# Summing the last unit in batch-sized scans, and the sixth and seventh pair by unit

## What was changed

The left-over decay is scanned unit by unit (two scans of 516 elements, each from an initial 1.0) instead of over the pair, and VectorE's order in the first stage is rearranged. Pair 6 joins the pairs whose base is stored plainly; the sums of pairs 5 and 6 are scanned and added in DRAM by unit. The last unit's result takes no separate addition: ahead of time VectorE writes the step differences of its base (decay part plus x) into `change`, and four scans, one for each sequence, start from the base's pad element and add both the difference and the weighted candidate at each step. Their output is stored plainly. Unit 14 is summed and finished as before.

```diff
-WHOLE = PAIRS - 2
+BY_UNIT = 5
+
+WHOLE = PAIRS - 1
...
+            def add_unit(u):
+                g, h = group_of(u)
+                k, j = divmod(u, 2)
+                pool.wait_ge(info_summed, summed(u))
+                pool.wait_ge(base_stored[k], 16)
+                pool.dma_start(
+                    out[g, :, h, :], info_of(k)[:, j, :], accum_op=ALU.add
+                ).then_inc(unit_added[u - 2 * BY_UNIT], 16)
...
-            for k in range(WHOLE):
+            for k in range(BY_UNIT):
                 add_info(k)
+            for u in range(2 * BY_UNIT, 2 * WHOLE):
+                add_unit(u)
...
-            def decay_left(k):
+            def decay_left(k, j):
...
-                    flat(total[:, k % 2, :, :])[:, ::-1],
-                    flat(retain[:, k % 2, :, :])[:, ::-1],
-                    flat(ones_at[:, :, :])[:, ::-1],
+                    total[:, k % 2, j, ::-1], retain[:, k % 2, j, ::-1], ones_at[:, j, ::-1],
                     1.0, ALU.mult, ALU.add,
                 ).then_inc(left_ready, 1)
...
+            change = steps(x_tile[:, 0, 0:TOK])
+            last_base = state[:, last % 2, 1, :]
+
+            def change_last():
+                dve.wait_ge(x_added[last], 16)
+
+                dve.wait_ge(cand_gated, gated(2 * MOVED - 1))
+                step_before = last_base.rearrange("p (b s) -> p b s", s=PAD)[:, :, 0:TIME]
+                nc.vector.tensor_tensor(change, behind_pads(last_base), step_before, ALU.subtract).then_inc(last_steps, 1)
+
+            def sum_last(b):
+
+                dve.wait_ge(cand_gated, gated(UNITS - 1))
+                dve.wait_ge(last_steps, 1)
+                t = info_of(last)[:, 1, b * PAD + 1 : (b + 1) * PAD]
+                nc.vector.tensor_tensor_scan(
+                    t, change[:, b, :], t, last_base[:, b * PAD : b * PAD + 1], ALU.add, ALU.add
+                ).then_inc(last_ready, 1)
...
-            for k in range(PAIRS):
+            for k in range(last):
                 norm_forget(k)
                 norm_input(k)
-
-                if k >= 1:
-                    weigh(k - 1)
                 decay_base(k)
-                if k < last:
-                    sum_gates(k + 1)
-                    decay_left(k)
-            result(0)
-            decay_left(last)
+
+                decay_left(k, 0)
+                sum_gates(k + 1)
+
+                decay_left(k, 1)
+                weigh(k)
+            norm_forget(last)
+            norm_input(last)
+            gate(0)
+            decay_base(last)
+            sum_info(0)
+            decay_left(last, 0)
+            decay_left(last, 1)
             result(1)
             weigh(last)
-            for k in range(2, WHOLE):
+            for k in range(2, BY_UNIT):
                 result(k)
-            for u in range(2 * WHOLE, UNITS):
+            for u in range(2 * BY_UNIT, UNITS - 1):
                 gate_candidate(u)
-                sum_whole(u)
-                finish_whole(u)
+                sum_unit(u)
+                if u >= 2 * WHOLE:
+                    finish_whole(u)
+                if u == 2 * BY_UNIT:
+
+                    change_last()
+            gate_candidate(UNITS - 1)
+            for b in range(GB):
+                sum_last(b)
```

More of the change, by code:

```diff
@@ L98, in build @@
         base_stored = [sem(f"base_stored{k}") for k in range(WHOLE)]
-        info_added = [sem(f"info_added{k}") for k in range(WHOLE)]
+        info_added = [sem(f"info_added{k}") for k in range(BY_UNIT)]
+        unit_added = [sem(f"unit_added{u}") for u in range(2 * BY_UNIT, 2 * WHOLE)]
         whole_stored = [sem(f"whole_stored{u}") for u in range(2 * WHOLE, UNITS)]
@@ L121, in build @@
         whole_ready = sem("whole_ready")
+        last_steps = sem("last_steps")
+        last_ready = sem("last_ready")
         last = PAIRS - 1
@@ L165, in gated, with summed @@
             return min(u // 2, MOVED) + max(0, u - 2 * MOVED) + 1
+        def summed(u):
+            return min(u // 2, BY_UNIT) + max(0, u - 2 * BY_UNIT) + 1
         def info_of(k):
@@ L226, in _ @@
                 g, h = group_of(u)
-                sp.wait_ge(whole_ready, n + 1)
+                if u < UNITS - 1:
+                    sp.wait_ge(whole_ready, n + 1)
+                else:
+                    sp.wait_ge(last_ready, GB)
                 sp.dma_start(out[g, :, h, :], info_of(u // 2)[:, u % 2, :]).then_inc(whole_stored[n], 16)
@@ L230, in _ @@
                 sp.wait_ge(base_stored[k], 16)
+            for k in range(BY_UNIT):
                 sp.wait_ge(info_added[k], 16)
+            for n in range(2 * (WHOLE - BY_UNIT)):
+                sp.wait_ge(unit_added[n], 16)
             for n in range(UNITS - 2 * WHOLE):
@@ L267, in add_info @@
                 g, q = divmod(k, GROUP_PAIRS)
-                pool.wait_ge(info_summed, k + 1)
+                pool.wait_ge(info_summed, summed(2 * k + 1))
                 pool.wait_ge(base_stored[k], 16)
@@ L341, in retained @@
                     act.wait_ge(decay_ready, k - 1)
-                    act.wait_ge(left_ready, k - 1)
+                    act.wait_ge(left_ready, 2 * (k - 1))
                 nc.scalar.activation(
@@ L473, in weigh @@
             def weigh(k):
-                dve.wait_ge(left_ready, k + 1)
+                dve.wait_ge(left_ready, 2 * (k + 1))
                 t = plain(weight[:, k, :, :])
@@ L484, in info_slot_freed @@
                     dve.wait_ge(decay_ready, PAIRS)
-                    dve.wait_ge(left_ready, PAIRS)
+                    dve.wait_ge(left_ready, UNITS)
             def gate_moved(k):
@@ L514, in sum_info, with sum_unit @@
                 ).then_inc(info_summed, 1)
-            def sum_whole(u):
+            def sum_unit(u):
                 k, j = divmod(u, 2)
@@ L525, in finish_whole @@
                 k, j = divmod(u, 2)
-                dve.wait_ge(info_summed, u - WHOLE + 1)
+                dve.wait_ge(info_summed, summed(u))
                 dve.wait_ge(x_added[k], 16)
@@ L529, in finish_whole, with gate @@
                 nc.vector.tensor_tensor(t, t, state[:, k % 2, j, :], ALU.add).then_inc(whole_ready, 1)
-            def result(k):
+            change = steps(x_tile[:, 0, 0:TOK])
[12 more added lines that the diff above has]
+                ).then_inc(last_ready, 1)
+            def gate(k):
                 if k < MOVED:
@@ L536, in result @@
                     gate_candidate(2 * k + 1)
+            def result(k):
+                gate(k)
                 sum_info(k)
```

## The program it belongs to

```python
f = sigmoid(x @ W_f.T + b_f); i = sigmoid(x @ W_i.T + b_i)
s = f + i + EPS
f, i = f / s, i / s
info = i * (x @ W_h.T + b_h)
L = cumsum(log(f + EPS), axis=time)
scaling = exp(L[-1] - L shifted by one step)     # what is left of a step at the end
hidden = cumsum(scaling * info, axis=time) + exp(L) * cond
return x + hidden
```

## Where the time went without the edit

| | |
|---|---|
| time, median of 3 | 164.96 us (164.89 to 165.05) |
| the profiled execution | 164.84 us, span 163.3 us on its slowest core |
| cores 0 to 5 | spans 162.6 to 163.1 and 163.3 us, granted TensorE clock 0.818 to 0.824 |
| cores 6 and 7 | spans 143.6 and 143.2 us, clock 0.990 and 0.994 |
| TensorE matmul | busy 155.8 us (95%) |
| VectorE | busy 116.3 us (71%) |
| ScalarE | busy 86.3 us (53%) |

### One profiled run, no edit

The page is one execution under the profiler, slowest core; times in us unless marked ns, Lnnn a source line. Parts: engine busy times, 40 slices in busy tenths (PEclk is TensorE's granted clock), DMA queues, the critical chain, the costliest instruction groups (busy, mean ns, idle before and its releaser), DMA issues.

```text
span 163.3 us, 1856 instructions; the slowest of 8 cores (143.2 to 163.3 us)
## 1 busy us (share of the span) xinstructions
PE 155.8 (95%) x588; PEld 126.8 (78%) x588; DVE 116.3 (71%) x89; ACT 86.3 (53%) x96; POOL 24.0 (15%) x39
## 2 busy tenths in 40 slices
PE   7799999999999999999999999999999999999960
PEld 2388888888888888888888888888888888888840
DVE  0455626986786785879569659749999957939883
ACT  3465479999599499589279379466512210000000
POOL 7000130071041012020200200110021222012000
PEclk9998888888888888888888888888888888888887
DMA  4999399629967986975273065052049895988631
GB/s 79 260 237 353 116 297 293 181 23 168 215 157 140 221 168 109 225 165 138 86 116 147 0 94 165 0 78 52 6 56 141 83 129 113 107 86 86 148 154 70
DMA packets 6634, 22.29 MB, mean 136 GB/s; under 512 B 992, under 2 KB 992, under 8 KB 5856
## 3 DMA queue, kind: packets, MB, share of 16 engines
q0 software_dynamic: 2880, 13.69, 48.5%
q1 hardware_dynamic: 3744, 8.48, 15.9%
HBM read 14.77 MB, written 7.40 MB: 136 GB/s over the span
## 4 chain that ended last, share of the span: by engine, by line
PE 92%; DMA 3%; DVE 2%; ACT 0%; issue 0%; SPq 0%; DVEq 0%; ACTq 0%
PE logits L634 28%; PE logits L633 28%; PE logits L632 28%; PE logits L603 9%; DMA weight<-w_gates_dram 3%; DVE retain L520 1%; DVE retain L504 0%; DVE retain L529 0%; ACT wg_high L318 0%; SPq L211 0%; DVEq L527 0%; DVEq L526 0%; DVEq L518 0%; DVEq L481 0%; DVEq L502 0%
## 5 line engine op out<-in xcount | busy, mean ns | idle before, releaser
L633 PE MATMUL logits<-x_low,wg_high 128*128 128x512 f32 x108 | 46.8, 433 | 0.0
L634 PE MATMUL logits<-x_high,wg_low 128*128 128x512 f32 x108 | 46.8, 433 | 0.0
L632 PE MATMUL logits<-x_high,wg_high 128*128 128x512 f32 x108 | 46.8, 433 | 0.0
L632 PE MATMUL logits<-x_high,wc_high 128*128 128x512 f32 x64 | 27.7, 433 | 0.0
L633 PE MATMUL logits<-x_low,wc_high 128*128 128x512 f32 x64 | 27.7, 433 | 0.0
L634 PE MATMUL logits<-x_high,wc_low 128*128 128x512 f32 x64 | 27.7, 433 | 0.0
L633 PEld LDWEIGHTS logits<-x_low,wg_high 128*128 128x128 f32 x108 | 23.6, 219 | 4.8
L632 PEld LDWEIGHTS logits<-x_high,wg_high 128*128 128x128 f32 x108 | 23.6, 219 | 4.7
L634 PEld LDWEIGHTS logits<-x_high,wg_low 128*128 128x128 f32 x108 | 23.6, 219 | 4.7
L433 DVE TENSOR_TENSOR total<-forget,weight 128x1024 f32<-128x1024 f32 x8 | 9.8, 1226 | 17.2 <-ACT weight L326 17.0
L456 DVE TENSOR_TENSOR_SCAN state<-retain,start_at 128x1032 f32<-128x1032 f32 x8 | 18.4, 2301 | 0.3 <-ACT retain L343 0.3
(11 more groups left out here) (48 smaller groups left out, 161.7 us busy)
## 6 DMA issues: line engine op xcount, KB each, us to landing
state<-x_rows_dram POOLq DMA_DIRECT2D x8, 516.0 KB, 6.5
out_dram<-state SPq DMA_DIRECT2D x6, 516.0 KB, 5.0
out_dram<-state POOLq DMA_DIRECT2D x4, 516.0 KB, 6.4
weight<-w_gates_dram SPq DMA_DIRECT2D x8, 256.0 KB, 7.8
x_high<-x_dram POOLq DMA_DIRECT2D x2, 1024.0 KB, 6.8
x_low<-x_dram POOLq DMA_DIRECT2D x2, 1024.0 KB, 10.2
x_tile<-x_rows_dram SPq DMA_DIRECT2D x4, 258.0 KB, 6.7
state<-x_rows_dram SPq DMA_DIRECT2D x2, 516.0 KB, 7.7
```

Of the source, the lines that this page charges most:

```text
L632: nc.tensor.matmul(bank[:, :], high, xh, start=c == 0, stop=False)
L633: nc.tensor.matmul(bank[:, :], high, xl, start=False, stop=False)
L634: done = nc.tensor.matmul(bank[:, :], low, xh, start=False, stop=c == KC - 1)
```

## Forecast, written ahead of the run

TensorE was taken to bound the kernel, leaving only work behind the last matmul to win: 2.10 us there becomes 1.6, 0.5 us less. Forecast 164.5 us against 164.96, with 8 in 10 between 164.1 and 164.9.

## Measured

New time over old: 0.9977, so close to no change.

The new kernel took 164.36 us (median of 14 executions, 163.93 to 164.84), the kernel before 164.89 us beside it (14, 164.54 to 165.08). The measured ratio, which is not the quotient of these two medians, is 0.9977 with a 95% interval of 0.9967 to 0.9988. That puts the gain at 0.38 us of 164.89, between 0.20 and 0.54; the medians lie 0.53 us apart.

A forecast was written before the change was run, and what follows sets the result against it.

The forecast's parts named there:

- What bounds the kernel: Chain that ended last: 92% TensorE; matmuls unchanged, so a win only behind the last one, a loss if VectorE or DMA outlasts it.
- The size: Behind the last matmul: four 128-element scans, about 0.43 us each, take 1.4 to 2.0 us, likeliest 1.6, replacing 2.10.
- The store behind it: Last store, behind the last unit's scans: keeps its 2.3 us.
- The first stage: Left-over decay, off the path: two half scans cost 2.46 instead of 2.30 us, but VectorE has idle time there.
- The transfers: Pairs six and seven added to DRAM by unit: last sum ready near 153.6, landing by about 160, before the last store.
- The way to a slower end that the prediction named: Four accumulating half transfers queue; the last, 3 to 4 us late, delays or outlasts the last store: about 165.6 us.

## Review

### Why the prediction was right

**What bounds the kernel.** The prediction held that only what lies behind the last matmul could win. The trace after has TensorE at 93% of the chain that ended last, and the last gate product on every core at a clock of 0.82 still waits about 0.2 us for the last matmul. So it was.

**The main cause.** The gain, 0.38 us by the measured ratio (0.20 to 0.54; the medians are 164.36 and 164.89 us), is VectorE's shorter work between the last matmul and the last store. From the last gate product's start to the last scan's end it fell from 2.96 to 2.54 us, by 0.42. With the last unit's change alone the kernel took 164.64 us against 165.02 beside it, 0.38 us less; with the last unit alone put back to one scan and an addition the gain was gone, a median of 165.40 us from three executions against the same 165.02.

**The size.** The prediction took 0.5 us off the path: 2.10 us of scan, gap and addition against 1.6 for four short scans. The four scans took 1.61 us. That the 1.6 came out so closely is in part luck: one scan was reckoned at 0.43 us from the longer ones (whose times give 0.42), four of which would be 1.72 without overlap and 1.45 with the 0.09 read from the trace, and 1.6 was a choice between. The neighbours did overlap, by 0.08, but one scan took 0.466, and the two went against each other. What was left out is that the first short scan starts 0.18 us behind the gate product and not 0.11 as the long one did: 2.10 - 1.61 - 0.07 = 0.42. The forecast of 164.5 us, a gain of 0.46, lies inside the measured interval of 0.20 to 0.54.

**The store behind it.** It was to keep its time, put at 2.3 us, the median of four stores. On the slowest core the last store took 2.1 us before and 2.0 after, so it kept it.

**The first stage.** The two half scans of the left-over decay were said to be absorbed by VectorE's idle time. VectorE's busy time between 13 and 157 us rose from 108.25 to 110.20 us, yet TensorE never waits for it: in that stretch it is busy for all 144.00 us before and after.

**The transfers.** The prediction had the last accumulating transfer land by about 160 us, before the last store. On the slowest core its data had moved by 158.0 us and the last store ran alone. That this costs nothing hangs on the clock. On the two cores of the same execution at 0.98 and 0.99 the last accumulating transfer still landed before the last store, but ran beside the stores: on the one looked at they took 5.0 us instead of 2.0, and the spans ended 4.1 and 4.3 us behind the last scan, against 2.6 and 2.7 before. Where a chip granted every core 0.98 or more, the change without its last unit's part was slower (medians 146.90 against 146.08 us, measured ratio 1.0036, 1.0006 to 1.0065), and the whole change with unit 14 added in DRAM as well took 147.73 us (1.0103, 1.0081 to 1.0124). The way to a slower end that the prediction named, accumulating transfers that queue and delay the last store, is thus real, but needs faster cores than those that set this result. What the new kernel itself takes with all cores at that clock was not measured.

**What stays open.** Whether the rest of the change is free at a clock of 0.82 is not settled: the three executions with the last unit put back overlap with those of before, and if the last unit is worth 0.42 us the rest may cost up to 0.22 by the interval (0.42 less 0.20). On a chip that granted its slower die 0.87 to 0.90 the new kernel took 157.32 us against 157.08, and 157.73 with the last unit put back. On the slowest core the span ended 2.5 us behind the last scan, so the loss came earlier. The cores of that die had a granted clock of 0.884 against 0.891 on average; the reason was not found. On the other die, at 0.915 to 0.918, the cores ended at 151.9 us on average against 152.3 before, but at 151.8 with the last unit put back and at 152.4 with pair 6 put back on VectorE: there it is pair 6's move that gains, and the main cause above, shown for cores at 0.82, is not seen.

### What to carry to other kernels

Where one engine bounds the whole span, price only the chain from its last instruction to the end, operation by operation with the gaps between; folding the last addition into the scan ahead of time paid 0.42 us here although the scan had to be cut in four. Work moved to accumulating transfers was free here only where none of them ran beside the last stores; landing before the last store was not enough (stores of 5.0 us instead of 2.0). Check that on the fastest cores of the trace too, since a core that runs faster issues them closer together. And compare times only between executions whose slowest cores were granted the same clock.

### What the runs showed of the hardware

The same program has three levels of time, which go with the granted clock: the kernel before took 165 us where its slowest cores had 0.82, 157 us at 0.87 to 0.90 and 146 us where all had 0.98 or more, near the 2.4 GHz level (0.82 lies between that and the 1.2 GHz level). The middle one is a mixture: in the new kernel's profile on that chip the slowest core was granted 0.81 from 60 to 80 us and 1.00 from 94 to 100 us, with TensorE busy throughout in both, and 0.886 in the mean. In the kernel before, TensorE was granted 0.98 over the first 13 us, in which it was busy for 11.06, and 0.81 from there to 157 us, in which it was busy throughout.

The Trainium skill, "TensorE: Matmul & The Clock Gate", Part 1 on the clock gate, tells of a limit at 13/16 of the clock, 81.2%, that takes a whole die. The 0.81 agrees. The whole die does not: in the new kernel's profile cores 4 and 5 had 0.992 and 0.983 while cores 6 and 7 of the same die had 0.825 and 0.823, and on the second chip some executions had one pair of cores at 0.82 and the other six at 0.98 or more.

The last two accumulating transfers of 258 KB took 4.1 us each from issue to landing (the two ahead of them 5.7) where sums came every 3.15 us, and 7.8 us on a core where they came about every 2 to 2.6; plain stores of 258 KB beside them went from 2.0 to 5.0 us.
